# A fused stencil and adapter kernel: another order of the first batch's work on five engines

## What was changed

Only the order and the place of work in the start change; what is computed stays the same.

- TensorE does 64 transposes of the identity into y_ps[1] before its first products.
- The ghost steps on VectorE are cut into four parts that stand between the first products of batch 0; their scratch moves from C to Yp. GpSimd waits for the ghosts only before Yp of half 1.
- The product with c_xm of half 1 is made in place in u_ps instead of in V; ScalarE writes the next u_ps after V is done.
- GpSimd adds both halves of B1 early, and makes D of half 2 (and starts its accumulating DMA into U) ahead of Yp of half 1; then come C, Ym's column and Yp of half 2.
- ScalarE scales dt (VectorE did), copies the up weights and vectors first, and makes the halved c_z after comb_rows(0). For batch 1 scale_by_dt stands behind two copies of x_ps.
- The first half of the expert weights is loaded ahead of B1 and c_z, and the raw down and up weights land in W.

```diff
         flat = lambda v: v.rearrange("p a b d -> p (a b d)")
-        z_terms = flat(C).rearrange("p (n d) -> p n d", n=4)
+        z_terms = flat(Yp).rearrange("p (n d) -> p n d", n=4)
...
         firstG = g[:, 0:2, :, :]
-        downN = U[:, 0, :, :].rearrange("p t h -> p (t h)")[:, 0:DD]
-        upN = U[:, 1, :, :].rearrange("p t h -> p (t h)")[:, 0:DD]
+        downN = W[:, :, :].rearrange("p t h -> p (t h)")[:, 0:DD]
+        upN = W[:, :, :].rearrange("p t h -> p (t h)")[:, DD:2 * DD]
...
             sp.dma_start(f[:, 0, :, :], x_v[0]).then_inc(f_in[0], 16)
-            sp.dma_start(B1s, grid_v[1][1]).then_inc(grid_in["B1"], 16)
-            sp.dma_start(c_z[:, :, :], grid_v[1][2]).then_inc(grid_in["B2"], 16)
 
             def load_expert(k):
                 some = slice(k * (E // 2), k * (E // 2) + E // 2)
                 sp.dma_start(expert[:, some, :], expert_W[some].rearrange("e p a -> p e a")).then_inc(expert_in[k], 16)
 
             load_expert(0)
+            sp.dma_start(B1s, grid_v[1][1]).then_inc(grid_in["B1"], 16)
+            sp.dma_start(c_z[:, :, :], grid_v[1][2]).then_inc(grid_in["B2"], 16)
+            load_expert(1)
             sp.dma_start(c_ym[:, :, :], grid_v[0][1]).then_inc(grid_in["A1"], 16)
-            load_expert(1)
...
             pool.wait_ge(grid_in["B1"], 16)
             add_b1(0)
+            add_b1(1)
...
 
-                pool.wait_ge(s["ghosts_ready"], 1)
+                pool.wait_ge(s["cf_ps"], 1)
                 pool.wait_ge(s["z_ready"], 1)
...
@@ -314,9 +316,22 @@
                 pool.tensor_tensor(out=D[:, 0, :, 1:H], in0=Z[:, :, 2:H + 1], in1=Z[:, :, 0:H - 1], op=ALU.subtract).then_inc(s["d_done"], 1)
                 pool.wait_ge(s["w_ready"], 1)
                 pool.tensor_tensor(out=C[:, 0, :, :], in0=f[:, 0, :, 0:H], in1=W[:, :, :], op=ALU.mult).then_inc(s["c_done"], 1)
-                add_b1(1)
+                pool.wait_ge(s["z_done"], 2)
+                pool.tensor_tensor(out=D[:, 1, :, 0:H - 1], in0=Z[:, :, H + 1:DD], in1=Z[:, :, H - 1:DD - 2], op=ALU.subtract).then_inc(s["d_done"], 1)
+                pool.wait_ge(s["xp_done"], 2)
+                pool.wait_ge(s["d_done"], 2)
+                pool.wait_ge(s["edge_done"], 2)
+                pool.dma_start(U[:, 1, :, :].rearrange("p t j -> p (t j)"), D[:, 1, :, :].rearrange("p t j -> p (t j)"),
+                               accum_op=ALU.add).then_inc(u_added[1], 16)
...
+
+                pool.wait_ge(s["ghosts_ready"], 1)
                 pool.wait_ge(s["coef_ready"], 5)
                 pool.tensor_tensor(out=Yp[:, 0, :, 0:H], in0=u[:, 0, :, 1:H + 1], in1=c_yp[:, :, 1:H + 1], op=ALU.mult).then_inc(s["y_done"], 1)
+                pool.wait_ge(s["w_ready"], 2)
+                pool.tensor_tensor(out=C[:, 1, :, :], in0=f[:, 0, :, H:DD], in1=W[:, :, :], op=ALU.mult).then_inc(s["c_done"], 1)
+                pool.wait_ge(s["cym_sum"], 1)
+                pool.tensor_tensor(out=Ym[:, 1, :, 0:1], in0=u[:, 0, :, H - 1:H], in1=c_ym[:, :, H - 1:H], op=ALU.mult).then_inc(s["ycol_done"], 1)
+                pool.tensor_tensor(out=Yp[:, 1, :, 0:H - 1], in0=u[:, 0, :, H + 1:DD], in1=c_yp[:, :, H + 1:DD], op=ALU.mult).then_inc(s["y_done"], 1)
...
 
-                if h == 0 and not known(b):
-                    first_products()
+                if not known(b):
+                    if h == 0:
+                        first_products()
                     return
...
 
+            act.wait_ge(s["dt_in"], 16)
+            for tile, factor in ((dt_u, 0.5), (dt_ps[0], 0.5), (dt_ps[1], 0.5), (dt_w[0], -1.0), (dt_w[1], -1.0)):
+                act.activation(tile[:, :], dt_all[:, :], ACT.Copy, scale=factor).then_inc(s["dt_ready"], 1)
...
                     act.wait_ge(f_in[k], batch_loads(b, k))
                 if isinstance(b, int) and b == 0:
                     if h:
-
-                        act.wait_ge(s["xp_done"], 1)
-                        act.wait_ge(s["xm_done"], 1)
-                        act.wait_ge(s["z_done"], 1)
+                        act.wait_ge(s["uv_done"], 1)
                     else:
                         act.wait_ge(s["dt_ready"], 5)
                         act.wait_ge(s["co_read"], 1)
...
 
-            scale_half(0, 0, 0)
-            scale_by_dt(0, 0)
             act.wait_ge(s["weights_t"], 1)
             act.activation(upT[:, :], x_ps[0][:, :], ACT.Copy).then_inc(s["weights_ready"], 1)
             act.wait_ge(s["vec_t"], 1)
             act.activation(vecT[:, :], y_ps[1][:, 0:P], ACT.Copy).then_inc(s["vec_ready"], 1)
+            scale_half(0, 0, 0)
             act.wait_ge(s["vec_ready"], 1)
             act.wait_ge(s["bias_ps"], 1)
             for c in range(CB):
                 act.activation(biasT[:, c, :], y_ps[0][:, c * P:c * P + ROWS], ACT.Identity,
                                bias=vecT[:, V_UPB + c:V_UPB + c + 1]).then_inc(s["bias_ready"], 1)
+            act.wait_ge(s["weights_t"], 2)
+            act.activation(downT[:, :, :].rearrange("p c a -> p (c a)"), x_ps[0][:, :], ACT.Copy).then_inc(s["weights_ready"], 1)
+            scale_by_dt(0, 0)
+            act.wait_ge(s["bias_ready"], CB)
+            comb_rows(0)
             act.wait_ge(grid_in["B2"], 16)
             for J in (slice(0, H + 1), slice(H + 1, DD)):
                 act.activation(c_z[:, :, J], c_z[:, :, J], ACT.Copy, scale=0.5).then_inc(s["z_ready"], 1)
-            act.wait_ge(s["weights_t"], 2)
-            act.activation(downT[:, :, :].rearrange("p c a -> p (c a)"), x_ps[0][:, :], ACT.Copy).then_inc(s["weights_ready"], 1)
             act.wait_ge(s["seeded"], 5)
             centre_weights(0, 0, 0)
-            act.wait_ge(s["bias_ready"], CB)
-            comb_rows(0)
+            comb_rows(1)
             scale_half(0, 0, 1)
-            comb_rows(1)
             comb_rows(2)
             centre_weights(0, 0, 1)
             comb_rows(3)
...
                 if not known(b):
 
                     scale_half(1, 1, 0)
-                    scale_by_dt(1, 1)
...
@@ -520,7 +534,7 @@
                         if not last:
                             if known(b):
                                 scale_half(b + 1, 1 - k, 0)
-                                scale_by_dt(b + 1, 1 - k)
+                            scale_by_dt(b + 1, 1 - k)
                             centre_weights(b + 1, 1 - k, 0)
...
 
+
+            for n in range(64):
+                pe.transpose(y_ps[1][:, (n % CB) * P:(n % CB) * P + P], ident, ident)
             pe.wait_ge(s["rows_in"], 96)
...
                             add(c, term[:, 0, t, :], (t - 1) % T, shift_up if t == 0 else ident)
+                    pe.wait_ge(s["ghosts_ready"], 1)
...
 
-            def row_ghosts():
...
+
+            def ghost_products():
                 dve.wait_ge(s["border_in"], 6 * 16)
                 dve.wait_ge(s["co_ps"], 1)
...
+
+            def ghost_sums():
                 dve.wait_ge(s["cz_read"], 1)
...
+
+            def ghost_differences():
                 dve.wait_ge(s["cf_read"], 1)
...
+
+            def ghost_totals():
...
             minus_grid()
-            dve.wait_ge(s["dt_in"], 16)
-            for tile, factor in ((dt_u, 0.5), (dt_ps[0], 0.5), (dt_ps[1], 0.5), (dt_w[0], -1.0), (dt_w[1], -1.0)):
-                dve.tensor_scalar(tile[:, :], dt_all[:, :], factor, None, ALU.mult).then_inc(s["dt_ready"], 1)
-
-            row_ghosts()
...
 
+                ghost_products()
                 dve.wait_ge(s["coef_ready"], 4)
 
-                dve.wait_ge(s["weights_t"], 2)
                 dve.wait_ge(s["vec_t"], 1)
                 dve.wait_ge(s["u_ps_ready"], 1)
                 dve.tensor_tensor(out=U[:, 0, :, :], in0=u_ps[:, :, :], in1=c_xp[:, :, 0:H], op=ALU.mult).then_inc(s["xp_done"], 1)
-                dve.tensor_tensor(out=V[:, 0, :, :], in0=u_ps[:, :, :], in1=c_xm[:, :, 0:H], op=ALU.mult).then_inc(s["xm_done"], 1)
+                ghost_sums()
                 dve.wait_ge(s["z_ready"], 1)
                 dve.tensor_tensor(out=Z[:, :, 0:H], in0=u_ps[:, :, :], in1=c_z[:, :, 0:H], op=ALU.mult).then_inc(s["z_done"], 1)
 
                 dve.wait_ge(s["u_ready"], 1)
                 dve.wait_ge(s["edge_ready"], 1)
-                dve.tensor_tensor(out=edge_part[:, 0, 1, :, :], in0=u[:, 0, :, 0:4], in1=c_edges[:, 0, 1, :, :], op=ALU.mult).then_inc(s["de_ready"], 1)
-                dve.wait_ge(s["de_ready"], 1)
-                dve.tensor_reduce(D[:, 0, :, 0:1], edge_part[:, 0, 1, :, :], AX.X, ALU.add).then_inc(s["edge_done"], 1)
+                dve.tensor_tensor(out=dedge_of(edge_part), in0=ends_of(u[:, 0, :, :]), in1=c_dedge, op=ALU.mult).then_inc(s["de_ready"], 2)
+                dve.wait_ge(s["de_ready"], 2)
+                for h, col in ((0, 0), (1, H - 1)):
+                    dve.tensor_reduce(D[:, h, :, col:col + 1], edge_part[:, h, 1 - h, :, :], AX.X, ALU.add).then_inc(s["edge_done"], 1)
+                dve.wait_ge(s["z_done"], 1)
```

(35 more changed lines are left out.)

## The computation

```python
# per batch b of 32; x[b], A_grid[i], B_grid[i] are 512 x 512 float32
df    = -(grad(A0 * f, axis 1) + grad(A1 * f, axis 2))
df   += 0.5 * (grad2(B0 * f, 1) + grad2(B1 * f, 2) + 2 * grad(grad(B2 * f, 2), 1))   # one-sided at the edges
x1    = relu(f + df * dt[b])
h     = gelu(x1 @ down_W.T + down_b)                # 512 x 128
e     = h @ expert_W[id[b]].T + expert_b[id[b]] + domain_emb[id[b]]
y     = e @ up_W.T + up_b + x1                      # residual
out   = layernorm(y) * ln_gamma + ln_beta
```

## Where the time went without the edit

| | before |
|---|---|
| median of 3 runs | 644.0 us (643.29 to 644.91) |
| the profiled execution | 643.67 us, span 641.8 us |
| TensorE matmul busy | 611.0 us, 95% |
| VectorE busy | 595.0 us, 93% |
| ScalarE busy | 541.9 us, 84% |
| GpSimd busy | 562.7 us, 88% |
| chain that ended last | GpSimd 57%, issue 20%, TensorE 13%, VectorE 4% |

### One profiled run, no edit

How to read it: one execution, slowest core, us unless ns; L and a number is a source line. 1 busy time by engine, 2 the same in 40 slices (tenths; PEclk the granted TensorE clock), 3 DMA queues, 4 the chain that set the end, 5 groups by cost and what they waited for, 6 DMA issues and landing times.

```text
span 641.8 us, 12776 instructions
## 1 busy us (share of the span) xinstructions
PE 611.0 (95%) x3907; PEld 463.4 (72%) x3907; DVE 595.0 (93%) x779; ACT 541.9 (84%) x991; POOL 562.7 (88%) x493
## 2 busy tenths in 40 slices
PE   2995999999999999999999999999999999999994
PEld 1454877777778777787778777787778777787782
DVE  7896799999999999999999999999999999999975
ACT  0764998888899998888899988888899988888874
POOL 2377799999999999999999999999999999999951
PEclk9997999999999999999999999999999999999998
DMA  8978367666666777666666777666666776666452
GB/s 270 332 287 207 99 181 210 159 194 183 174 176 189 207 213 195 170 192 180 173 180 188 208 213 193 171 192 177 174 182 187 213 213 188 175 189 178 89 182 98
DMA packets 33903, 121.65 MB, mean 190 GB/s; under 512 B 3663, under 2 KB 5766, under 8 KB 29150
## 3 DMA queue, kind: packets, MB, share of 16 engines
q1 hardware_dynamic: 24208, 87.80, 36.4%
q0 software_dynamic: 9264, 33.05, 29.9%
q10 hardware_dynamic: 414, 0.59, 0.3%
HBM read 50.09 MB, written 38.31 MB: 138 GB/s over the span
## 4 chain that ended last, share of the span: by engine, by line
POOL 57%; issue 20%; PE 13%; DVE 4%; ACT 2%; DMA 1%; POOLq 1%; ACTq 0%; DVEq 0%
POOL YmDYp L369 19%; POOL C L362 10%; POOL YmDYp L343 8%; POOL YmDYp L345 8%; PE x_ps L645 6%; POOL U L352 4%; POOL var_eps L374 3%; PE x_ps L689 3%; POOL rstd L376 2%; PE y_ps L679 2%; DMA YmDYp<-in_L_cond_B_grid_dram 1%; PE y_ps L681 1%; POOL YmDYp L359 1%; POOL Z L338 1%; DVE c_ym L805 1%
## 5 line engine op out<-in xcount | busy, mean ns | idle before, releaser
L362 POOL TENSOR_TENSOR C<-f,W 128x1024 f32<-128x1024 f32 x63 | 159.4, 2529 | 4.9 <-ACT W L441 0.8
L369 POOL TENSOR_TENSOR YmDYp<-u,c_yp 128x1020 f32<-128x1020 f32 (+1 forms) x63 | 149.4, 2372 | 0.0
L645 PE MATMUL x_ps<-wide,YmDYp 128*128 128x128 f32 x1008 | 141.4, 272 | 6.8 <-ACT xT L518 6.7
L645 PEld LDWEIGHTS x_ps<-wide,YmDYp 128*128 128x128 f32 x1008 | 117.1, 141 | 23.6 <-issue 23.3
L679 PE MATMUL y_ps<-comb,hT 128*128 128x512 f32 x256 | 131.0, 593 | 0.8 <-ACT hT L541 0.8
L689 PE MATMUL x_ps<-xT,downT 128*128 128x512 f32 x256 | 115.2, 593 | 0.7 <-ACT xT L518 0.7
L681 PEld LDWEIGHTS y_ps<-wide,xbT 128*128 128x128 f32 x512 | 64.0, 140 | 67.5 <-issue 67.5
L431 ACT ACTIVATE u_ps<-f,dt_u 128x1024 f32<-128x1024 f32 x64 | 71.4, 1116 | 45.5 <-DVE V L917 38.1
L941 DVE SCALAR_TENSOR_TENSOR y_ps<-y_ps,neg_mean,gamma 128x512 f32<-128x512 f32 x128 | 90.2, 751 | 4.6 <-ACT spent L499 4.6
L957 DVE SCALAR_TENSOR_TENSOR g<-y_ps,rstd,beta 128x512 f32<-128x512 f32 x128 | 89.7, 742 | 1.6 <-POOL rstd L376 1.3
L899 DVE TENSOR_TENSOR Z<-u_ps,c_z 128x1024 f32<-128x1024 f32 x62 | 75.9, 1225 | 14.8 <-ACT u_ps L431 13.0
(11 more groups left out here) (141 smaller groups left out, 1093.2 us busy)
## 6 DMA issues: line engine op xcount, KB each, us to landing
f<-in_x_dram SPq DMA_DIRECT2D x32, 1024.0 KB, 4.9
out_dram<-g SPq DMA_DIRECT2D x64, 512.0 KB, 2.7
U<-YmDYp POOLq DMA_DIRECT2D x63, 512.0 KB, 5.0
comb<-comb_dram SPq DMA_DIRECT2D x32, 258.0 KB, 4.3
comb_dram<-staged SPq DMA_DIRECT2D x1, 1032.0 KB, 4.4
c_c<-in_L_cond_B_grid_dram SPq DMA_DIRECT2D x1, 1024.0 KB, 5.0
c_xm<-in_L_cond_A_grid_dram SPq DMA_DIRECT2D x1, 1024.0 KB, 9.6
g<-in_L_cond_B_grid_dram SPq DMA_DIRECT2D x1, 1024.0 KB, 14.6
```

Of the source, the lines that this page charges most:

```text
L362: pool.tensor_tensor(out=C[:, h, :, :], in0=f[:, k, :, J], in1=W[:, :, :], op=ALU.mult).then_inc(s["c_done"], 1)
L369: pool.tensor_tensor(out=Yp[:, h, :, 0:n], in0=u[:, k, :, lo:lo + n], in1=c_yp[:, :, lo:lo + n], op=ALU.mult).then_inc(s["y_done"], 1)
L645: return pe.matmul(bank[:, t_out * P:t_out * P + P], term, place, start=start, stop=stop, is_transpose=True, skip_group_check=True)
```

## A guess before measuring

The start, paced by VectorE's chain to V of half 2, then ScalarE, was taken to set the change. Terms -2.0 + 0.5 = -1.5 us, perhaps another 0.5 us from the clock, gave 642.0 us, range 639.2 to 645.0.

## Timing with the edit

Change in run time: +0.44%.

| | before | after |
|---|---|---|
| device time, median of 6 runs | 643.83 us | 647.01 us (646.67 to 648.99) |
| ratio to before, 95% interval | | 1.0044 (1.003 to 1.0058) |
| span of the profiled execution | 641.8 us | 644.6 us |
| VectorE, end of V of half 2, batch 0 | 52.07 us | 55.95 us |
| TensorE restarts behind it | 55.84 us | 57.82 us |

The kernel is slower by 0.44%. The last rows say where: from the first down product on, both kernels take the same time within 0.4 us. All but 0.3 us of the 2.8 us between the spans are in the start.

A forecast was written before the change was run, and what follows sets the result against it.

The forecast's parts named there:

- What the start gains or loses is carried to the end one to one: First 56 us: nothing in the loop gets shorter, so the start's gain or loss reaches the end about one to one.
- Moving scale_by_dt behind two copies of x_ps gives 2.0 us: Between V of half 2 and TensorE's restart: ScalarE's 1.99 us scale_by_dt leaves the path, giving 2.0 us.
- V of half 2 ends 0.5 us later, give or take 2: VectorE's start chain: opposing savings and waits net to V of half 2 ending 0.5 us later, give or take 2.
- one or two new ones of about 2 us each: VectorE's start chain: ghost steps, and C and Yp of half 2, meet on SBUF; one or two further 2 us waits.
- V minus D of half 1 no longer waits: VectorE, half 1: reading u_ps, V minus D takes 1.22 us instead of 3.36, so 2.1 us go.
- that start as hardly earlier: Z of half 1 still waits for ScalarE's halved c_z, begun at 26.08 us before the change and hardly earlier after.
- The way that the prediction had named as its strongest on the other side: Start: C and Yp of half 2 hold VectorE up, ghosts wait too; V moves 4 us, kernel ends at 646 us.
- The half-speed stretch after TensorE's idle shrinks with the idle: TensorE after its start idle: the half-speed stretch (clock 0.53) may shrink, for another 0.5 us.
- The 64 transposes are mostly hidden: TensorE, before its first products: the 64 transposes may bring those products forward, mostly hidden; no size given.

## Review

### Why the prediction was wrong

The main cause of the outcome: GpSimd's C and Yp of half 2 of the first batch were put beside VectorE's c_ym sum (the addition of a grid to c_ym) and its Ym of half 1. All of these read two operands from SBUF, and the later one of such a pair waits until the other engine's operation has ended. The c_ym sum went from 2.96 to 3.46 us and Ym from 1.21 to 3.35 us, 2.6 us of the 3.9 us by which V of half 2 ended later (55.95 us instead of 52.07). With C and Yp held until VectorE's sums were done, V ended at 52.16 us and the kernel took 642.7 us, 1.6 us less than before, where the change as made took 647.0. That wait returned more than the change had lost there, since it also took out 1.75 us by which the c_ym sum had waited for GpSimd before the change. With Yp alone held, the kernel took 645.8 us.

The Trainium skill, SBUF — State Buffer, section "Who interferes with whom", says that a DVE instruction with two SBUF inputs contends with a GpSimd instruction that reads SBUF, and calls the ports that they share "an exclusive lock". By that rule, the trace agrees: Ym of 1.21 us started 0.06 us after a Yp of 2.33 us and took 3.35 us, while U of half 2, which reads u_ps in PSUM, took 1.21 us beside GpSimd's D. The wait goes either way: in the kernel before, an addition of 2.36 us to c_c on GpSimd started 1.12 us before the end of VectorE's V minus D, and took 3.34 us.

Point by point:

- **What the start gains or loses is carried to the end one to one.** Right. From the first down product to the end of the span it is 578.5 us before, 578.8 after, 578.8 with C and Yp held, and 578.5 with only scale_by_dt moved.
- **Moving scale_by_dt behind two copies of x_ps gives 2.0 us.** Right in mechanism, nearly in size. On the kernel before, alone, it gave 1.7 us (1.0 to 2.4); undone in the changed kernel it cost 1.9 us (5.1 us over the runs of before instead of 3.2). The wait between V and TensorE's restart fell from 3.77 to 1.87 us. GpSimd could take its later start: with its first D of batch 1 at 60.54 us instead of 55.64, the rest of the span grew by 0.4 us at most.
- **V of half 2 ends 0.5 us later, give or take 2.** This is the step that failed. It ended 3.9 us later. The prediction named the right kind of wait, but counted one or two new ones of about 2 us each (2.6 us in its sum), and set against them 2.1 us that V minus D of half 1 no longer waits. That saving was real (1.22 us instead of 3.36). The new waits were five and came to 5.8 us: 1.6 us at a 32-element edge product beside GpSimd's D, 0.8 us at a ghost addition beside its C, 0.8 us at c_yp beside D of half 2, 0.5 us more at the c_ym sum beside C, and 2.1 us at Ym beside Yp. Less the 2.1 us saved that is 3.7 of the 3.9 us. The first two lie ahead of Z of half 2, which started 0.4 us later although Z of half 1 had started 3.0 us earlier; the prediction had that start as hardly earlier. Only the waits beside C and Yp of half 2 were taken out by a run; the other three (3.2 us) are read from the trace. The way that the prediction had named as its strongest on the other side (V 4 us later, 646 us) is what happened, and it had given a slower kernel a chance of 0.13.
- **The half-speed stretch after TensorE's idle shrinks with the idle.** Wrong. The idle fell from 6.75 to 4.87 us, but the clock stayed at its lower level for 4.8 us of work behind the restart (57.82 to 62.6 us, from a mean of 0.84 over 62 to 64 us) where it had been 3.9 us. Both traces show the lower level for 6.8 us (52.9 to 59.7, and 55.8 to 62.6 us), and the shorter idle used up only 2.0 us of it instead of 2.9. The down product, 1.98 us late at the restart, was 2.45 us late: this term cost 0.5 us instead of giving 0.5. The idle does not settle it alone: with C and Yp held, TensorE idled 4.87 us as well and did only 3.5 us of work at the lower level; with scale_by_dt put back it idled 6.75 us and did 3.0. What decides when the level falls and returns stays open.
- **The 64 transposes are mostly hidden.** Wrong for the new order. Without them the changed kernel took 653.4 us, which is 9.1 us over the runs of before instead of 3.2. ScalarE now makes the up weights, the bias and the first combined rows before the halved c_z; these copies wait for TensorE, whose first four products took 3.75 us instead of 1.98, and the halved c_z began 7.4 us later.

So the sum read -2.0 (scale_by_dt) + 0.5 (V) - 0.5 (clock), and the traces had -1.9 + 3.9 + 0.5 and 0.3 us more behind it: 2.8 us of span.

Left open: what the ghost steps between the products cost by themselves was read from the trace (3.2 us of work and 0.8 us of waiting between the two Z) and not tried alone.

### What to carry to other kernels

When work moves between VectorE and GpSimd, list for every operation on either whether all its operands are in SBUF, and lay the two orders beside each other: a pair that meets costs the whole rest of the other's operation, however small the waiting one is. If one engine has slack, make it wait for a stretch in which the other reads PSUM; here one wait turned 647.0 us into 642.7, partly by taking out a wait that the kernel had before the change. And a saving in the middle of a chain counts only up to the next wait, so follow it to the operation that sets the end before adding it up.

### What the runs showed of the hardware that was not expected

- The pace of the first matmuls differs between executions of the same code. The changed kernel and the two kernels that hold GpSimd's C and Yp, or Yp alone, are the same up to there, and yet 16 expert products (for the table of combined rows) took 7.13 us in the changed kernel's execution and 8.83 us in both others; the copies of the first combined rows waited, and Z of half 1 started at 26.12 us in the first, 27.56 with Yp held and 26.88 with C and Yp held. The granted clock names the difference: with Yp held it read 0.69 and 0.50 over 20 to 22 and 22 to 24 us (0.51 and 0.64 with C and Yp held), and 1.00 from 20 to 28 us in the changed kernel. Why the level fell in two executions and not in the third stays open; the idle ahead of the first products does not tell, since with scale_by_dt put back it was 1.45 us and the products took 7.13 us again, with 0.20 us in the changed kernel. A start that hangs on ScalarE's copies of such products gets that spread.
- In the first microseconds the clock column does not show the pace. Two windows of the changed kernel both read 1.00, with 22 transposes in one (0.21 us each) and 43 in the next (0.12 us each). Behind the restart a granted clock of 0.50 goes with 0.22 us a matmul of that size, and 1.00 with 0.11. Without the transposes the column reads 1.00 from 12 to 17 us as well, while four products take 3.75 us instead of 1.98. The rows have the stretch, its length, busy time and number of instructions of PE, PEld, DVE, ACT and POOL, granted clock, DMA share and GB/s:

```profile
2.00:7.00 5.00, 4.60 (x22) 4.60 (x23) 4.81 (x25) 0.00 (x0) 3.53 (x7) 1.00 0.97 343
7.00:12.00 5.00, 5.00 (x43) 5.00 (x42) 1.57 (x6) 1.99 (x6) 0.00 (x0) 1.00 0.87 221
```
